# Full-size convolution matmuls, eight chunks in one loop turn, scatter by pairs and long rows at the end

## The chip, the cores and the metric

The kernel runs on one core of a Trainium2 chip. The metric is the device time of one execution in microseconds (us). Engines are named as the profile names them: PE (TensorE), PEld (its weight loads), DVE (VectorE), ACT (ScalarE), POOL (GpSimd), SP (SyncE, which only issues transfers here).

## What is computed

The reference is a Mamba layer, a layer norm, a mixture-of-experts layer in which each expert chooses its tokens, and a second layer norm, all in 32-bit floats. The input has 8 sequences of 2048 rows of 256 numbers, 16384 rows in all.

```python
proj = x @ W_in;  u, z = split(proj)                      # 256 -> 512 + 512
uc = silu(sum_k u[t - 3 + k] * conv_w[:, k] + conv_b)     # 4 taps, each channel by itself
dt_r, B, C = split(uc @ W_x);  dt = softplus(dt_r @ W_dt + b_dt)
h = exp(dt * A) * h + dt * uc * B                         # 16 states for each of 512 channels
y = sum_n h * C + uc * D;  x = layernorm(x + (y * silu(z)) @ W_out)
probs = softmax(rms_norm(x) @ router.T + bias)            # 16 experts, each takes its 1024 best rows
out.at[rows].add(gate * fc2(gelu(fc1(rows))))             # scaled by the sum of a row's gates
x = layernorm(x + out)
```

## The kernel before

There are three phases with a barrier after each: `mamba_phase`, `experts_phase` and `final_phase`.

**The scan phase** (`mamba_phase`) walks 32 chunks of 512 rows (`CH`), four to a sequence. Channels lie on partitions, 4 groups (`m`) of 128. A chunk has 16 steps, one for each state `n`. In a step POOL multiplies `dt * uc * B` into one of four buffers `h` (`drive`, L971), ACT makes `exp(dt * A)` for each group in one of two PSUM banks (`decay`, L659), DVE runs the recurrence over the 512 columns of a group (`scan`, L826), and PE turns the result over, 128 columns (`q`) at a time (`turn_h`, L439). Quarters 0 and 1 of it DVE adds into `yT` with the weight C (`add_h`, L842); quarters 2 and 3 ACT scales (`scale_h`, L669), and PE adds them up in `sum_ps` (`sum_h`, L449). `hT_ps` has one bank for ACT and one for DVE, so that a turn waits until the turn before it in its bank has been read. The turns of step n-1 run beside the scans of step n.

Beside the steps of chunk c runs the rest of the work: the output projection, norm and router of chunk c-1, the projections and step sizes of chunk c+1 and the input projection and convolution of chunk c+2. Its place is written out by hand in the tables `PE_AT`, `ACT_AT`, `DVE_AT` and `POOL_AT` (L18 to L27): 8.3 is the second gap of step 8. Each engine runs its list strictly in order. On PE a step is: `turn_h` 2, `turn_h` 0, the work at .0, `turn_h` 3, the work at .3, `sum_h`, `turn_h` 1, the work at .6. On ACT it is: `scale_h` 2, `decay` 2, .0, `scale_h` 3, `decay` 3, .3, `decay` 0 of the next step, .6, `decay` 1 of the next step, .8. On DVE: scans 0 and 1, .0, `add_h` 0, scan 2, .3, scan 3, `add_h` 1, `carry`, .6.

The side work on PE uses two PSUM banks (`f_ps`) in turn, in the order of the table (`bank`): a use waits until the last reader of its bank is through. Names that the text uses: `project_u` (L358), `convolve` (L373), `project_z` (L381), `project_x`, `turn_c`, `project_dt` (L405), `under` and `skip` (the term `uc * D`), `turn_y`, `output` (L468), `turn_xn` (L476), `route` (L483). The convolution is a matmul with a diagonal matrix for each tap. Before, it works in 64x64 quarters of PE on two groups at once: `W_in` and `conv_w` come with their columns regrouped, so that the two groups of a pair share their halves, and a call (one pair, one tap) issues four quarter matmuls into both banks. `silu_uc` and `silu_z` run back to back on ACT at 13.6 and need another activation table than `decay`.

The loop `chunks` has 4 chunks in a turn and 8 turns.

**The experts phase** goes through 16 experts. PE gathers the list of rows (`make_list`), runs `fc1` (L1363) and `fc2` (L1375); POOL fetches the rows (L1550) and adds 8 blocks of 128 result rows into `x1` in memory by indirect transfers (`scatter`, L1569). The results of an expert come in four pairs of blocks (`given`); `scatter` waits for all four.

**The final phase** takes 512 rows at a time in four buffers: SP loads (L1632), DVE takes the statistics, POOL the root, ACT scales (L1695) and issues the store (L1699). The line that places rows on partitions puts row `q * 128 + p` of a block on partition p, so a transfer moves runs of one row (1 KB).

Of the kernel before, what the change touches and what calls it, by code (L numbers as in the profile page):

```python
# [79 lines left out]
def mamba_phase(nc, d):  # L80
# [30 lines left out]
    order = []  # L111
    for _, _, j, name in uses:
        use, part = divmod(j, PARTS.get(name, 1))
        if part == 0:
            order += [(name, 2 * use), (name, 2 * use + 1)] if name == "conv" else [(name, use)]
# [3 lines left out]
    with ExitStack() as ctx:  # L119
# [206 lines left out]
        def _(pe):  # L326
# [1460 lines left out]
```

## Time and profile before

| | us |
|---|---|
| median of 3 runs (5213.54 to 5242.55) | 5219.6 |
| the profiled execution | 5212.99 |
| its span, first to last instruction | 5211.2 |
| start, up to the first scan | 92.1 |
| scan phase, first to last scan | 3783.8 |
| between the scans and the experts' stretch of full PE | 284.1 |
| experts, up to the last matmul records | 915.3 |
| last scatters and barrier | 23.7 |
| final phase | 112.2 |

Over the span PE was busy 4368.3 us (84%), DVE 3943.1 (76%), POOL 3823.3 (73%) and ACT 3406.1 (65%). In the rows below a line of the timeline or of the groups is: start, duration (groups: count, busy time, mean), engine, line, operation, output<-inputs, shape, and in brackets the idle time of the engine before it and what ended it. PE records overlap, since a matmul's end is modelled; the distance between two starts tells what one costs in a row. A 32-bit matmul has two records, a transpose one. A table of stretches gives the busy time of each engine in each, the granted TensorE clock (1.00 is 2.4 GHz, 0.5 is 1.2 GHz) and the use of the DMA engines.

### The profile page before, as it was taken

Reading aid. Unit: us, or ns where it says so; the run is one execution under the profiler, and the core shown is the slowest. Engines: PE = TensorE matmul, PEld = TensorE weight load, DVE = VectorE, ACT = ScalarE, POOL = GpSimd, SP = SyncE. Lnnn points to the kernel's source line nnn. Section 1 sums busy time; section 2 is a strip of 40 time slices with the busy share of each in tenths; the row PEclk is TensorE's granted clock in tenths of the full one; section 3 lists DMA queues with packets and bytes.
Section 4 is the critical chain, followed back from the end, with each engine's and each line's share of the span. In section 5 each row is a group of like instructions: output and inputs, shape, how many; then the busy total and the mean of one; then the engine's idle time right before and its main releaser. Section 6 shows DMA issues by size and latency. Waiting matters only on the chain. (4 is left out here: it accounts for less than half of the span.)

```text
span 5211.2 us, 81149 instructions
## 1 busy us (share of the span) xinstructions
PE 4368.3 (84%) x25822; PEld 2584.0 (50%) x25822; DVE 3943.1 (76%) x4983; ACT 3406.1 (65%) x5548; POOL 3823.3 (73%) x1388
## 2 busy tenths in 40 slices
PE   6888888888888888888888888888871499999990
PEld 3544454454544454454454444545541266666660
DVE  4889888888888988898888898889877633433325
ACT  5878787787778877887878787778760123332225
POOL 2888888888778888887878888888850177777753
PEclk9999999999999999998999999999995699999995
DMA  1111111111111111121111111111111133333328
GB/s 58 57 50 58 51 50 62 60 62 50 58 51 50 58 50 51 62 69 53 50 58 50 51 58 50 50 63 60 61 42 22 45 76 73 80 71 73 75 44 265
DMA packets 172985, 322.84 MB, mean 62 GB/s; under 512 B 36776, under 2 KB 142444, under 8 KB 151708
## 3 DMA queue, kind: packets, MB, share of 16 engines
q1 hardware_dynamic: 127004, 266.34, 15.3%
q0 software_dynamic: 28672, 34.69, 4.1%
q10 hardware_dynamic: 16896, 16.78, 0.9%
q8 instruction: 201, 3.29, 0.3%
q14 instruction: 212, 1.74, 0.1%
HBM read 246.28 MB, written 71.47 MB: 61 GB/s over the span
## 5 line engine op out<-in xcount | busy, mean ns | idle before, releaser
L971 POOL TENSOR_TENSOR sb_h<-sb_dtu,sb_b_row 128x2048 f32<-128x2048 f32 x512 | 2316.9, 4538 | 708.5 <-PE hT_ps L439 503.0
L826 DVE TENSOR_TENSOR_SCAN sb_h<-da_ps,sb_state,sb_h 128x512 f32<-128x512 f32 x1536 | 1898.8, 1270 | 188.3 <-ACT da_ps L659 184.0
L439 PEld LDWEIGHTS hT_ps<-sb_ident,sb_h 128*128 128x128 f32 x8208 | 924.1, 145 | 1280.6 <-issue 608.9
L439 PE MATMUL hT_ps<-sb_ident,sb_h 128*128 128x128 f32 x8208 | 1284.6, 289 | 321.9 <-ACT sb_chT L669 265.4
L659 ACT ACTIVATE da_ps<-sb_dt,sb_a_neg 128x512 f32<-128x512 f32 x2050 | 1404.8, 688 | 190.8 <-DVE sb_h L826 186.1
L669 ACT ACTIVATE sb_chT<-hT_ps,sb_cT 128x512 f32<-128x512 f32 x1026 | 700.4, 683 | 370.6 <-PE hT_ps L439 367.5
L842 DVE SCALAR_TENSOR_TENSOR sb_yT<-hT_ps,sb_cT,sb_yT 128x512 f32<-128x512 f32 x1026 | 755.9, 737 | 125.5 <-PE hT_ps L439 107.6
L826 DVE TENSOR_TENSOR_SCAN sb_h<-da_ps,sb_h 128x512 f32<-128x512 f32 x512 | 605.0, 1212 | 121.0 <-ACT da_ps L659 95.3
L449 PE MATMUL sum_ps<-sb_chT,sb_ident 64*64 64x512 f32 x4104 | 603.7, 658 | 109.8 <-ACT sb_chT L669 108.2
L1569 POOL DMA_INDIRECT rows_x<-sb_give,sb_idx x128 | 434.7, 3396 | 113.7 <-ACT sb_give L1434 74.5
L1375 PE MATMUL o_ps<-sb_w,sb_hT 128*128 128x256 f32 x2048 | 452.1, 380 | 0.0
L1363 PE MATMUL h_ps<-sb_xeT,sb_w 128*128 128x512 f32 x1024 | 442.1, 592 | 0.0
L1375 PEld LDWEIGHTS o_ps<-sb_w,sb_hT 128*128 128x128 f32 x2048 | 385.7, 190 | 52.3 <-issue 0.7
L1517 DVE TENSOR_TENSOR sb_yb<-o_ps,sb_b 128x512 f32<-128x512 f32 x64 | 44.3, 692 | 446.3 <-PE o_ps L1375 446.3
L1550 POOL DMA_INDIRECT sb_rows<-rows_table,sb_idx x128 | 125.2, 978 | 349.5 <-DVE sb_idx L1486 280.1
L1423 ACT ACTIVATE sb_hT<-h_ps,sb_b 128x512 f32<-128x512 f32 x256 | 184.2, 720 | 245.5 <-PE h_ps L1363 245.5
L1434 ACT ACTIVATE sb_give<-sb_yb,sb_gates 128x256 f32<-128x256 f32 x128 | 58.0, 500 | 433.1 <-DVE sb_yb L1517 433.1
L1363 PEld LDWEIGHTS h_ps<-sb_xeT,sb_w 128*128 128x128 f32 x1024 | 193.3, 190 | 237.2 <-issue 237.0
L381 PE MATMUL f_ps<-sb_xT,sb_w_in 128*128 128x512 f32 x528 | 258.9, 603 | 38.1 <-DVE sb_lg_wide L868 36.1
L373 PE MATMUL f_ps<-sb_u,sb_conv_d 64*64 64x512 f32 x2176 | 286.1, 610 | 5.0 <-ACT sb_uc L602 3.1
L449 PEld LDWEIGHTS sum_ps<-sb_chT,sb_ident 64*64 64x64 f32 x4104 | 124.4, 139 | 333.4 <-issue 325.1
L358 PE MATMUL f_ps<-sb_xT,sb_w_in 128*128 128x512 f32 x544 | 270.2, 602 | 19.5 <-DVE sb_d_diag L898 16.0
(172 smaller groups left out, 5224.3 us busy)
## 6 DMA issues: line engine op xcount, KB each, us to landing
sb_b_row<-b_rows SPq DMA_DIRECT2D x130, 1024.0 KB, 4.6
sb_w<-in_W SPq DMA_DIRECT2D x32, 1024.0 KB, 6.3
rows_table<-sb_row SPq DMA_DIRECT2D x33, 544.0 KB
sb_xT<-in_xT SPq DMA_DIRECT2D x34, 512.0 KB, 4.1
sb_xk<-in_x SPq DMA_DIRECT2D x33, 512.0 KB, 4.3
rows_x<-sb_xk SPq DMA_DIRECT2D x33, 512.0 KB
sb_x_f<-rows_x SPq DMA_DIRECT2D x32, 512.0 KB, 5.2
out<-sb_out_f ACTq DMA_DIRECT2D x32, 512.0 KB, 5.6
```

The lines of the kernel that those rows point to most:

```text
L358: mm = pe.matmul(front("u", m), w_in[:, k, m * P:(m + 1) * P], xT[:, slot, k, :], start=k == 0, stop=k == KD - 1, skip_group_check=True)
L373: mm = pe.matmul(out[part * HP:(part + 1) * HP, :], conv_d[rows, m, k, rows], u[rows, m, k:k + CH], start=k == 0, stop=k == TAPS - 1, skip ...
L439: t = pe.transpose(hT_ps[:, 0 if q in ON_ACT else 1, m * P:(m + 1) * P], h[:, slot, m, q * P:(q + 1) * P], ident[:])
L449: mm = pe.matmul(sum_ps[block * HP:(block + 1) * HP, half, :], ident[rows, rows], chT[rows, block, :], start=False, stop=last, skip_group_ ...
L659: act.activation(da_ps[:, m % 2, :], dt[:, slot, m, :], ACT.Exp, scale=a_neg[:, m, n:n + 1]).then_inc(decayed.sem, 1)
L669: act.activation(chT[:, q - 2, :], hT_ps[:, 0, :], ACT.Copy, scale=cT[:, slot, q, n:n + 1]).then_inc(scaled.sem, 1)
L826: dve.tensor_tensor_scan(h[:, n % 4, m, :], da_ps[:, m % 2, :], h[:, n % 4, m, :], before, ALU.mult, ALU.add).then_inc(scanned.sem, 1)
L842: dve.scalar_tensor_tensor(yT[:, slot, q, :], hT_ps[:, 1, :], cT[:, slot, q, n:n + 1], yT[:, slot, q, :], ALU.mult, ALU.add).then_inc(adde ...
L971: pool.tensor_tensor(h[:, n % 4], dtu[:, slot], b_row[:, n // GN % 2, n % GN, :].unsqueeze(1).to_broadcast([P, M, CH]), ALU.mult).then_inc ...
L1363: mm = pe.matmul(h_ps[:, n % 2, 0:HW], w1[:, par, k, f * P:(f + 1) * P], xeT[:, par, k, hf * HW:(hf + 1) * HW], start=k == 0, stop=k == KD ...
L1375: mm = pe.matmul(o_ps[:, n % 2, q % 2, :], hT[:, f, q * P:(q + 1) * P], w2[:, par, f, :], start=f == 0, stop=f == FT - 1)
L1569: pool.indirect_dma_start(out=d["x1"], out_offset=bass.IndirectOffsetOnAxis(ap=idx[:, par, q:q + 1], axis=0), in_=give[:, par, q, :], in_o ...
```

## The change

The convolution's matmul takes a whole group: `convolve` is called for each of 4 groups and 4 taps and issues one 128x128 matmul over 512 columns, each group with its own bank and its own waits. The regrouping of `W_in` and `conv_w` on the host goes. The tables hold 16 places for the convolution in place of 8, and most other places have moved. A turn of the loop has 8 chunks (4 turns); the parity of buffers and the start of a sequence (`j % SEQ`) stay as they were. `scatter` waits for each pair of blocks by itself. In the final phase partition p of a block holds rows 4p to 4p+3, so that a transfer moves runs of 4 KB.

```diff
-PE_AT = dict(x=(0.0, 0.0, 0.3, 0.6), c=1.6, dt=(2.0, 2.0, 2.6, 3.6), under=(1.0, 1.3), y=(2.3, 3.0, 3.3, 4.3),
-             out=(4.6, 4.6, 5.3, 5.6), u=(5.6, 6.0, 6.0, 6.3, 6.6, 7.0, 7.3, 7.3), conv=(8.0, 8.0, 8.3, 8.6, 9.6,
-             10.3, 10.6, 11.0), xn=(11.6, 12.3), route=12.6, logits=15.6, z=(13.0, 13.3, 13.6, 13.6, 14.0, 14.0,
-             15.0, 15.0), skip=(14.3, 15.3))
-ACT_AT = dict(sum=(0.6, 0.8), x=1.3, c=1.6, dt=(2.0, 2.3, 2.8, 3.6), exp=(3.3, 4.3, 4.6, 5.3), ln=5.8, halo=2.8,
-              u=(6.3, 6.8, 7.3, 7.3), conv=(8.8, 9.3, 11.3, 11.6), silu=13.6, x1=(6.3, 7.8, 8.0, 9.3), row=(7.6,
-              8.3, 10.0, 10.8), xn=(11.3, 12.3), z=(13.3, 13.8, 14.3, 15.6), skip=(14.6, 15.6), exps=14.8,
-              logits=15.8, probs=15.8)
-DVE_AT = dict(gate=(2.6, 3.0, 3.6, 4.0), add=(5.3, 6.0), norm=6.0, logits=13.6, probs=15.6)
-POOL_AT = dict(dt=(9, 9, 12, 12, 13, 15), root=8)
+PE_AT = dict(x=(0.0, 0.3, 0.3, 0.6), c=1.6, dt=(1.6, 2.0, 2.3, 3.0), under=(1.0, 1.3), y=(2.6, 3.0, 3.6, 4.3),
+             out=(4.3, 5.3, 5.6, 5.6), u=(6.0, 6.0, 6.0, 6.3, 6.6, 7.0, 7.0, 7.3), conv=(7.6, 8.0, 8.3, 8.6, 8.6,
+             9.0, 9.3, 9.6, 10.0, 10.3, 10.6, 10.6, 11.0, 11.0, 11.3, 11.6), xn=(12.0, 12.0), route=12.3,
+             logits=14.6, z=(12.6, 12.6, 13.0, 13.0, 13.3, 13.6, 14.0, 14.3), skip=(14.6, 14.6))
+ACT_AT = dict(sum=(0.6, 1.0), x=1.0, c=1.6, dt=(1.8, 2.3, 2.6, 3.3), exp=(3.0, 3.3, 4.6, 5.6), ln=5.8, halo=0.8,
+              u=(6.3, 6.6, 7.0, 7.6), conv=(9.6, 10.3, 11.3, 11.8), silu=12.6, x1=(6.8, 6.8, 7.3, 9.0), row=(7.6,
+              9.6, 10.6, 11.0), xn=(12.0, 12.3), z=(12.8, 13.3, 13.8, 14.6), skip=(14.6, 14.8), exps=13.8,
+              logits=15.8, probs=15.3)
+DVE_AT = dict(gate=(2.6, 3.3, 4.0, 4.0), add=(5.6, 6.0), norm=6.0, logits=12.6, probs=14.0)
+POOL_AT = dict(dt=(10, 10, 11, 12, 13, 15), root=8)
...
+    ROUND = 2 * SEQ
...
-            with eng.Fori(0, NCH // SEQ) as i:
-                for j in range(SEQ):
-                    body(Count(i, SEQ, j), j)
+            with eng.Fori(0, NCH // ROUND) as i:
+                for j in range(ROUND):
+                    body(Count(i, ROUND, j), j % SEQ)
...
-            def convolve(g, pair, k):
+            def convolve(g, m, k):
                 if k == 0:
...
-                for half in range(2):
-                    rows = slice(half * HP, (half + 1) * HP)
-                    out = front("conv", 2 * pair + half)
-                    for part in range(2):
-                        m = 2 * pair + part
-                        mm = pe.matmul(out[part * HP:(part + 1) * HP, :], conv_d[rows, m, k, rows], u[rows, m, k:k + CH],
-                                       start=k == 0, stop=k == TAPS - 1, skip_group_check=True)
...
+                    bank("conv", g, m, [(halo_put, g, None), (u_copied, g, m)])
+                mm = pe.matmul(front("conv", m), conv_d[:, m, k, :], u[:, m, k:k + CH],
+                               start=k == 0, stop=k == TAPS - 1, skip_group_check=True)
...
-                    wait(pool, given, (e + 1) * PAIRS)
-                    pool.sem_inc(waited, 1)
+                        pool.sem_inc(waited, 1)
                     for q in range(KT):
+                        if q % 2 == 0:
+                            wait(pool, given, e * PAIRS + (q // 2 + 1))
+                            pool.sem_inc(waited, 1)
...
-            return t.rearrange("(c q p) d -> c p q d", q=Q, p=P)[c.value()]
+            return t.rearrange("(c p q) d -> c p q d", q=Q, p=P)[c.value()]
```

## Rows read from the trace of the kernel before

**Rows 1.** Stretches of the span: the scan phase and the final phase

```profile
core 0: us, PE busy (x) PEld busy (x) DVE busy (x) ACT busy (x) POOL busy (x), PEclk, DMA share, GB/s
92.10:3875.90 3783.80, 3312.68 (x19988) 1876.94 (x19987) 3346.11 (x4156) 3012.80 (x4891) 3093.64 (x957) 0.96 0.16 55
...
5099.00:5211.20 112.20, 0.00 (x0) 0.00 (x0) 65.95 (x321) 66.34 (x128) 32.24 (x32) 0.50 0.90 299
```

**Rows 2.** Waits of DVE in the scan phase: total us, times, longest

```profile
DVE sb_h L826 <- ACT da_ps L659: 279.3, 191, 18.0
DVE sb_yT L842 <- PE hT_ps L439: 105.7, 154, 1.8
DVE sb_h L826 <- issue: 22.9, 7, 3.4
```

**Rows 3.** Stretches of chunk 9: steps 0-2, 3-6, 7-11 and 12-15

```profile
1153.00:1173.50 20.50, 20.25 (x127) 11.58 (x126) 19.13 (x22) 16.54 (x32) 14.27 (x4) 1.00 0.37 133
1173.50:1205.50 32.00, 28.86 (x160) 18.47 (x159) 29.51 (x43) 24.60 (x37) 21.24 (x13) 0.95 0.08 34
1205.50:1237.50 32.00, 27.54 (x194) 12.44 (x192) 30.79 (x35) 26.16 (x45) 31.72 (x9) 1.00 0.10 34
1237.50:1269.00 31.50, 25.81 (x150) 15.27 (x150) 25.95 (x33) 26.97 (x43) 30.50 (x8) 0.95 0.17 51
```

**Rows 4.** The same stretches of chunk 10: steps 0-2 and 12-15

```profile
1269.00:1292.00 23.00, 22.98 (x126) 12.77 (x125) 19.20 (x23) 16.38 (x32) 13.71 (x4) 0.85 0.36 119
...
1356.50:1391.50 35.00, 28.91 (x151) 17.89 (x150) 26.04 (x32) 26.97 (x43) 30.46 (x8) 0.85 0.16 46
```

**Rows 5.** Convolution matmuls (groups), and 64 full-size matmuls in a row (timeline)

```profile
L373 PE MATMUL f_ps<-sb_u,sb_conv_d 64*64 64x512 f32 x2176 | 286.1, 610 | 5.0 <-ACT sb_uc L602 3.1 <-ACT sb_u L595 1.9
...
5020.08 27.63 PE L1363 MATMUL h_ps<-sb_xeT,sb_w 128*128 128x512 f32 x64
```

**Rows 6.** Timeline of PE: two calls of the convolution and what follows, step 8

```profile
1212.68 1.95 PE L373 MATMUL f_ps<-sb_u,sb_conv_d 64*64 64x512 f32 x16
1214.56 0.66 PE L439 MATMUL hT_ps<-sb_ident,sb_h 128*128 128x128 f32 x4
```

**Rows 7.** Timeline of PE in step 12: second `turn_xn`, and `route`

```profile
1239.81 1.03 PE L476 MATMUL f_ps<-sb_ident,sb_row 128*128 128x128 f32 x4
...
1243.47 1.86 PE L483 MATMUL f_ps<-sb_w_r,sb_xnT 128*128 128x16 f32 x16
```

**Rows 8.** Timeline of ACT and of DVE around the silu

```profile
1249.97 1.28 ACT L607 ACT_TABLE_LOAD   x1
...
1256.29 0.69 ACT L659 ACTIVATE da_ps<-sb_dt,sb_a_neg 128x512 f32<-128x512 f32 x1
...
1257.02 1.28 DVE L826 TENSOR_TENSOR_SCAN sb_h<-da_ps,sb_state,sb_h 128x512 f32<-128x512 f32 x1 [4.37 <-ACT da_ps L659]
```

**Rows 9.** Timeline of ACT and of DVE at the end of step 6

```profile
1204.25 0.60 ACT L685 ACTIVATE sb_xk<-sb_xk,sb_shift,sb_scales 128x256 f32<-128x256 f32 x1 [1.39 <-POOL sb_scales L1014]
...
1205.47 1.28 DVE L826 TENSOR_TENSOR_SCAN sb_h<-da_ps,sb_state,sb_h 128x512 f32<-128x512 f32 x1 [0.94 <-ACT da_ps L659]
```

**Rows 10.** Timeline of PE at the start: the second pair's convolution of chunk 0

```profile
31.88 3.67 PE L373 MATMUL f_ps<-sb_u,sb_conv_d 64*64 64x512 f32 x32 [1.55 <-ACT sb_uc L602]
```

**Rows 11.** Timeline of POOL: first and last scatter of the last expert

```profile
5077.79 1.55 POOL L1569 DMA_INDIRECT rows_x<-sb_give,sb_idx  x1 [41.25 <-ACT sb_give L1434]
...
5090.83 1.56 POOL L1569 DMA_INDIRECT rows_x<-sb_give,sb_idx  x1 [0.30 <-issue]
```

**Rows 12.** Two blocks of ACT in the final phase

```profile
5122.49 2.07 ACT L1695 ACTIVATE sb_out_f<-sb_x_f,sb_shift_f,sb_rstd_f 128x256 f32<-128x256 f32 x4 [0.82 <-DVE sb_shift_f L1661]
...
5125.37 2.07 ACT L1695 ACTIVATE sb_out_f<-sb_x_f,sb_shift_f,sb_rstd_f 128x256 f32<-128x256 f32 x4 [0.81 <-DVE sb_shift_f L1661]
```

**Rows 13.** Transfers of 512 KB, us to landing: runs of 4 KB, then 1 KB

```profile
sb_xT<-in_xT SPq DMA_DIRECT2D x34, 512.0 KB, 4.1
sb_xk<-in_x SPq DMA_DIRECT2D x33, 512.0 KB, 4.3
```

More of the change, by code:

```diff
@@ L100, in mamba_phase @@
     assert NCH % SEQ == 0 and SEQ == 4
+    ROUND = 2 * SEQ
+    assert NCH % ROUND == 0
     TURN = (2, 0, 3, 1)
@@ L110, in mamba_phase @@
     PARTS = dict(x=M, u=KD, conv=TAPS, z=KD, out=2)
[L111 to L115, printed above, removed]
+    order = [(name, j // PARTS.get(name, 1)) for _, _, j, name in uses if j % PARTS.get(name, 1) == 0]
     assert len(order) % 2 == 0
@@ L361, in project_u @@
                     mm.then_inc(u_made.sem, 1)
-            def convolve(g, pair, k):
+            def convolve(g, m, k):
                 if k == 0:
-                    bank("conv", g, 2 * pair, [(halo_put, g, None), (u_copied, g, 2 * pair + 1)])
-                    bank("conv", g, 2 * pair + 1)
-                    pe.sem_inc(pe_waited, 1)
-                for half in range(2):
-                    rows = slice(half * HP, (half + 1) * HP)
-                    out = front("conv", 2 * pair + half)
-                    for part in range(2):
-                        m = 2 * pair + part
-                        mm = pe.matmul(out[part * HP:(part + 1) * HP, :], conv_d[rows, m, k, rows], u[rows, m, k:k + CH],
-                                       start=k == 0, stop=k == TAPS - 1, skip_group_check=True)
-                    if k == TAPS - 1:
-                        mm.then_inc(conv_made.sem, 1)
+                    bank("conv", g, m, [(halo_put, g, None), (u_copied, g, m)])
+                mm = pe.matmul(front("conv", m), conv_d[:, m, k, :], u[:, m, k:k + CH],
+                               start=k == 0, stop=k == TAPS - 1, skip_group_check=True)
+                if k == TAPS - 1:
+                    mm.then_inc(conv_made.sem, 1)
             def project_z(f, slot, m, k):
@@ L495, in _ @@
                     project_u(first, 0, m, k)
-            for pair in range(M // 2):
+            for m in range(M):
                 for k in range(TAPS):
-                    convolve(first, pair, k)
+                    convolve(first, m, k)
             for m in range(M):
@@ L506, in _ @@
                     project_u(first + 1, 1, m, k)
-            for pair in range(M // 2):
+            for m in range(M):
                 for k in range(TAPS):
-                    convolve(first + 1, pair, k)
+                    convolve(first + 1, m, k)
             for m in range(M):
@@ L1720, in host_layout @@
     a["xT"] = xT
-    a["W_dt"], a["W_out"] = g["W_dt"], g["W_out"]
-    paired = np.arange(DI).reshape(DI // (2 * P), 2, 2, P // 2).transpose(0, 2, 1, 3).reshape(DI)
-    a["W_in"] = np.concatenate([g["W_in"][:, :DI][:, paired], g["W_in"][:, DI:]], axis=1)
+    a["W_in"], a["W_dt"], a["W_out"] = g["W_in"], g["W_dt"], g["W_out"]
     w_x = np.zeros((DI, DP + R), np.float32)
@@ L1727, in host_layout @@
     a["W_r"] = np.ascontiguousarray(g["router_weight"].T)
-    a["conv_w"], a["A_log"] = np.ascontiguousarray(g["conv_w"][paired]), g["A_log"]
+    a["conv_w"], a["A_log"] = g["conv_w"], g["A_log"]
     for n in ("conv_b", "b_dt", "D_param"):
```

## The prediction

> **What bounds the kernel now.** I read the stretches of the span first. The scan phase is 3783.8 of 5211.2 us, 118.2 us for each of 32 chunks; DVE is busy 3346.1/32 = 104.6 us of that and PE 3312.7/32 = 103.5 [rows 1]. Neither engine is full, so the next view is the waits. DVE idles 13.7 us in a chunk. The largest wait, for `decay` on ACT, is (279.3 - 18.0)/32 = 8.2 us of it (18.0 is the one wait before the first scan), and 105.7/32 = 3.3 us is for turns from PE; seven waits of 22.9/7 = 3.3 us end with no event of another engine, one behind each turn of the loop [rows 2]. The timeline tells what the ACT wait is. The two silu and their two table loads hold ACT from 1249.97 to 1256.29, 6.3 us, and two banks of `decay` cover only part of it: DVE stands 4.37 us [rows 8]. Another 0.94 us comes from `make_x1`, which waits 1.39 us on ACT for POOL's root, with the next `decay` queued behind it [rows 9].
>
> Third, a chunk cut into four. In steps 0-2 PE is busy 20.25 of 20.5 us, in steps 7-11 DVE 30.79 of 32.0, in steps 12-15 neither [rows 3]. The same cut of chunk 10 is 2.5 us longer in steps 0-2 and 3.5 us in steps 12-15, at a granted clock of 0.85 in place of 1.00 and 0.95 [rows 3, 4]. DVE's busy time is the same in both. So part of the 118.2 us is TensorE at 1.2 GHz: in chunk 10 PE fell to it after thin work (32-row matmuls with `turn_h` in steps 1-2, waits with small `turn_xn` and `route` in step 12).
>
> In the final phase the DMA engines are busy 0.90 of 112.2 us, PE not at all [rows 1].
>
> **The change part by part.** The sum is made against the profiled execution, 5213.0 us, which is 1.8 us more than its span and 6.6 us under the median of 5219.6; I take the changed kernel's median to lie like the profiled run.
>
> *Convolution in steps 7-11.* Quarters took 286.1/34 = 8.4 us in a chunk. After, 4 groups x 4 taps x 2 records of 128x512 at 27.63/64 = 0.43 us are 13.8 us: +5.4 us of PE [rows 5]. The Trainium skill (TensorEngine Tiling, Theoretical Speedup and Key Properties) speaks against the change: four 64x64 tiles work at once, though a change of mode drains the engine. Four at once without a drain would be 6.9 us a chunk, and the change +6.9; the trace has two calls and their way back to a transpose at 1214.56 - 1212.68 = 1.88 us, against 1.72 for four full records, so a part of the gain was already lost [rows 5, 6]. PE is busy 27.5 us of the 32.0 of these steps at full clock [rows 3]; with 5.4 more and one `turn_xn` (about 0.5) gone it needs 32.4, just over DVE's 30.8. Cover is there, but all of it is used. Taken +0.7 us; bounds 0 and +5.4 (no bubble can be filled).
>
> *Step 12.* Both `turn_xn` come at 12.0 and `route` at 12.3, which waits for both copies. When `turn_h` 3 is through, ACT has `scale_h` 3, `decay` 3 and the second copy to do, three operations of 0.69 with their waits, so PE stands about 3 us. Queued behind it are `sum_h` and `turn_h` 1, for which `add_h` 1 on DVE waits; before, `sum_h` and `turn_h` stood between [rows 7]. But the silu now starts at 12.6, one step earlier, and ACT needs for that only scan 2 of step 12, not `add_h` 1. DVE's wait for PE, some 2.2 us by this count, then lies inside ACT's 6.3 us, and the 4.37 us wait shrinks to about 2.6. Step 15 loses all its side work on PE, step 14 gets it. For steps 12-15 I take 0; bounds -1.5 (of the 5.5 us that DVE idles there [rows 3], all but the 4.37, and a little of that) and +3.0 (PE's wait in full).
>
> *Steps 0-6.* `make_x1` moves to 6.8, behind the POOL root: -0.9 us [rows 9]. `project_dt` starts at 1.6, so that step 1 grows and step 2 shrinks; two gates stand at 4.0, and `output` waits for both. I can't tell these two apart from nothing and take -0.3 for them: -1.2 us together, bounds -3 and +1.
>
> Sum for a chunk: +0.7 + 0 - 1.2 = -0.5 us, x 32 = **-16**. The earlier `halo`, `row` and `exps` have slack on ACT; POOL's two `dt` steps move from 9 to 10 in a stretch in which POOL is full (31.72 of 32.0) [rows 3], its total there unchanged and its reader DVE later than before, so 0. SP's queue waits for `project_z`, done earlier, and for `probs`, from 15.8 to 15.3: 0.
>
> *Turns.* Seven waits at a turn become three: 4 x 3.3 = **-13** [rows 2]. A fall of the clock behind a turn would add to it, at most 3.5 us each [rows 3, 4]: bound -27; the other bound is 0, if the pause only let late engines catch up.
>
> *Start.* A pair of chunk 0 takes 3.67 us on PE and would take 16 x 0.43 = 6.9: +3.2 for each of 4 pairs in the start, all ahead of the first scan, +12.9 [rows 5, 10]. The second pair's wait for two copies, 1.55 us, goes, as each group waits for its own bank; twice makes -3.1, and the first group starts a little earlier. Taken **+8**, bounds 0 and +13.
>
> *Scatter.* For the last expert the first of 8 scatters starts when its fourth pair is given, and they start 13.04/7 = 1.86 us apart [rows 11]. With a wait for each pair only the last two are left then: 6 x 1.86 = **-11**; bound 0. For the other experts PE covers all of it.
>
> *Final phase.* Unhindered, ACT takes 5125.37 - 5122.49 = 2.88 us for a block, 92 us for 32, of 112.2 [rows 1, 12]; so no transfer can save over some 12 us. Runs of 4 KB land 512 KB in 4.1 us, of 1 KB in 4.3 [rows 13]: 5% of a stretch that is 0.90 DMA, **-5**; bounds 0 and -12. By the Trainium skill (DMA: Bandwidth & Descriptors, Specifications) runs of 512 bytes are enough for full rate, and the sum would be 5 us higher; the rows show a small gain.
>
> Sum: 5213 - 16 - 13 + 8 - 11 - 5 = **5176**, given as 5175. The scan term's own bounds are -4.5 and +9.4 us a chunk; ends that all its parts reach together are unlikely, and I take -1.5 and +0.7, so 5120 to 5215 for this case.
>
> **The rivals.** *Two waits one after the other (slower).* Place: step 12. If ACT comes to the silu only after DVE is released, because `decay` 3 or the copy is late, PE's 3 us and the whole 4.37 us add up: 32 x 3 = +96, **5270**. It decides from the point at which `add_h` 1 of step 12 ends later than the silu's start. For it: PE loses nearly all its reserve ahead of that step, so it comes late to it. Against it: ACT's next `decay` needs only scan 2.
>
> *The clock stays up (faster).* PE's work in steps 7-11 is fuller, and one `project_dt` (32 rows) moves from step 2 to step 1. If PE no longer falls in steps 0-2 and 12-15, the mean chunk loses what it stands over chunk 9, 2.2 us, and the rest of that chunk's own falls, some 0.8 by its 0.95 [rows 1, 3]: 32 x 3 = -96 in place of -16, **5096**. Against it: the new wait before `route` is thinner than what stood there.
>
> *It does not do what it says.* The scan keeps its time, the pause at a turn is only moved, the DMA term is nothing: 5213 - 11 + 8, **5210**.
>
> **How the numbers follow.** Forecast 0.50, two waits 0.25, clock 0.20, nothing 0.05. The range 5085 to 5280 takes in the forecast's whole spread and the centre of both rivals, with a little room for their sizes; left out are the outer parts of both, under 0.2. A measurement here tells about 0.5%, 26 us, from no change. Faster by more than that (under 5187 against the profiled run): two thirds of the forecast, 0.34, and the clock, 0.20: 0.54. Slower by more (over 5239): most of the two-waits case, 0.21, and 0.01 of the forecast: 0.22. Within: 0.24.
>
> **What would show it.** PE busy in the scan phase up by some 5 us a chunk; steps 7-11 near 32.7 us with PE near full; the silu wait of DVE near 2.6 us, with a wait for PE of 2 us just ahead of it (5 us or more with the silu wait unchanged is the first rival); granted clock of the scan phase over 0.96 for the second. Three waits without a releaser in place of seven. First scan at 100 us. Last scatter two blocks behind the last pair, final phase near 107 us. I am wrong if chunks at full clock differ from 116 us by more than 2, or if the falls of the clock move.

## The result, and the profile after

The changed kernel takes **5038.0 us** (median, 5035.8 to 5052.2; before beside it 5221.9), a ratio of 0.9648, 95% interval 0.9614 to 0.9682. Forecast was 5175, with a range from 5085 to 5280: the direction was right, the size too small by 137 us. The profiled execution took 5052.2 us (span 5050.4), the slowest of its four, as the one of the kernel before, 5213.0, was its fastest: the traces hold 161 of the 184 us between the medians, and 14 of the miss of 137 lie between the profiled execution and the median.

The stretches of the changed kernel: scan phase, last scatters with the barrier, final phase (columns as in [rows 1]).

```profile
99.38:3729.00 3629.62, 3357.86 (x18966) 1939.42 (x18966) 3339.36 (x4159) 3026.81 (x4895) 3093.05 (x957) 0.98 0.17 57
4928.60:4941.50 12.90, 0.31 (x2) 0.00 (x0) 0.69 (x1) 0.91 (x2) 3.11 (x2) 0.59 0.25 29
4941.50:5050.40 108.90, 0.00 (x0) 0.00 (x0) 65.80 (x321) 66.67 (x128) 32.25 (x32) 0.50 0.85 308
```

The start is 99.4 us (92.1 before), the last scatters 12.9 (23.7), the final phase 108.9 (112.2), all near their terms. The runs below agree on the last two: from PE's last matmul to the final phase's first load it is 23.7 to 23.8 us in the four kernels with the old scatter and final phase (before, conv_only, x1_new, dt_full) and 12.4 to 12.6 in the other 16, and the final phase is 112.1 to 112.8 against 107.3 to 112.0. The miss is the **scan phase: 3629.6 us in place of 3783.8**, -154 where the terms gave -29 (-16 for the chunks, -13 for the turns). DVE's busy time there is the old one (3339 and 3346); in chunks 5 to 30 its idle time fell from 13.8 to 8.7 us a chunk. PE's rose by only 45 us, 1.4 a chunk, where the full convolution adds 5.4: the granted clock went from 0.96 to 0.98 [rows 1], and the rest of PE's work became shorter.

Waits of DVE in the scan phase (total us, times, longest), of the changed kernel and then one more of the kernel before:

```profile
DVE sb_yT L833 <- PE hT_ps L430: 193.3, 139, 5.7
DVE sb_h L817 <- ACT da_ps L650: 82.3, 163, 19.4
DVE sb_h L817 <- POOL sb_h L962: 7.5, 3, 2.5
...
DVE sb_yT L833 <- issue: 3.0, 3, 1.0
```

```profile
DVE sb_yT L842 <- issue: 7.6, 7, 1.7
```

Against [rows 2], the wait for `decay` fell from 279.3 to 82.3 us (19.4 of it ahead of the first scan), the wait for turns rose from 105.7 to 193.3. At a turn of the loop DVE waits twice, ahead of a scan and ahead of an `add_h`: seven turns cost 22.9 + 7.6 us before, three cost 7.5 + 3.0 now (the scan's wait is put down to POOL's `drive` here). So the waits at turns went from 30.5 to 10.5 us. Chunk 9, cut as in [rows 3]:

```profile
1128.11:1148.91 20.80, 20.60 (x134) 12.12 (x134) 19.47 (x25) 16.25 (x29) 17.06 (x5) 1.00 0.41 132
1148.91:1179.35 30.44, 27.18 (x148) 17.14 (x147) 29.29 (x42) 24.69 (x37) 20.20 (x13) 0.94 0.10 36
1179.35:1210.71 31.36, 31.28 (x161) 16.02 (x159) 30.84 (x38) 25.81 (x44) 29.67 (x8) 1.00 0.09 34
1210.71:1241.13 30.42, 26.23 (x157) 15.85 (x155) 25.63 (x34) 27.80 (x45) 30.19 (x8) 0.94 0.19 53
```

In steps 7-11 PE is now busy 31.28 of 31.36 us, and the stretch is still 0.6 us shorter than before. Steps 12-15 lost 1.1 us. Step 12 on PE, ACT's silu beside it being at 1215.73 to 1222.06, and on DVE (timelines):

```profile
1212.29 0.60 PE L430 MATMUL hT_ps<-sb_ident,sb_h 128*128 128x128 f32 x4
1215.14 1.96 PE L474 MATMUL f_ps<-sb_w_r,sb_xnT 128*128 128x16 f32 x16 [2.25 <-ACT sb_xnT L685]
1217.03 1.84 PE L440 MATMUL sum_ps<-sb_chT,sb_ident 64*64 64x512 f32 x8
1218.80 1.11 PE L430 MATMUL hT_ps<-sb_ident,sb_h 128*128 128x128 f32 x4
```

```profile
1220.04 0.75 DVE L833 SCALAR_TENSOR_TENSOR sb_yT<-hT_ps,sb_cT,sb_yT 128x512 f32<-128x512 f32 x1 [3.88 <-PE hT_ps L430]
...
1222.78 1.28 DVE L817 TENSOR_TENSOR_SCAN sb_h<-da_ps,sb_state,sb_h 128x512 f32<-128x512 f32 x1 [0.23 <-ACT da_ps L650]
```

PE waits 2.25 us for the second copy, falls to 1.2 GHz behind that wait in every chunk, and DVE waits 3.88 us for `turn_h` 1. The silu runs beside all of it, and DVE then waits 0.23 us for `decay`, against 4.37 before [rows 8]. So it is ACT, by a little, and not PE that ends this stretch.

For the comparisons below, the mean length of each step (first scan to next first scan, chunks 5 to 30, us, worked out from the scans' starts):

```
step   before  after  conv16  x1_old  tail_old  head_old  route_alone  dt_full
0-1     13.58  13.24   13.57   13.23    13.54     13.31      13.23      13.60
2        8.93   7.64    8.90    8.06     8.00      7.66       8.08       7.31
3        7.50   6.69    7.71    6.68     6.62      7.22       6.74       7.22
4        7.11   8.11    7.29    8.31     8.12      6.76       8.43       6.69
5        7.41   6.62    7.56    6.62     6.62      7.61       6.62       7.37
6        9.57   8.65    9.57    9.57     8.65      8.55       8.64       9.58
7-11    31.98  31.39   31.72   31.24    31.39     31.92      31.38      31.98
12       6.74  10.71    6.08   11.49     6.08     10.99       6.03       6.86
13       7.09   7.18    6.87    7.64     8.39      7.52      13.40       7.04
14      11.00   6.49   12.18    6.49     9.89      6.49       7.07      10.87
15       7.53   6.44    7.51    6.44     7.22      6.43       6.72       7.54
```

### The profile page after: what moved, and what is told of

It reads as the page before. It is cut to its first block and busy times, and to the rows that moved or that the text cites. A ratio compares the mean times of both kernels' runs of the same rounds, so it can differ in the third digit from the quotient of the medians.

```text
span 5050.4 us, 78864 instructions
## 1 busy us (share of the span) xinstructions
PE 4431.1 (88%) x24734; PEld 2656.0 (53%) x24734; DVE 3935.7 (78%) x4983; ACT 3420.4 (68%) x5548; POOL 3802.7 (75%) x1388
## 5 line engine op out<-in xcount | busy, mean ns | idle before, releaser
L430 PE MATMUL hT_ps<-sb_ident,sb_h 128*128 128x128 f32 x8208 | 1222.8, 281 | 86.8 <-ACT sb_chT L660 36.6
L440 PE MATMUL sum_ps<-sb_chT,sb_ident 64*64 64x512 f32 x4104 | 588.5, 643 | 62.5 <-ACT sb_chT L660 58.3
L364 PE MATMUL f_ps<-sb_u,sb_conv_d 128*128 128x512 f32 x1088 | 536.3, 593 | 0.0
L1562 POOL DMA_INDIRECT rows_x<-sb_give,sb_idx x128 | 414.8, 3240 | 71.0 <-issue 41.6
L1354 PEld LDWEIGHTS h_ps<-sb_xeT,sb_w 128*128 128x128 f32 x1024 | 193.3, 190 | 237.2 <-issue 237.0
L459 PE MATMUL f_ps<-sb_w_out,sb_sz 128*128 128x256 f32 x1056 | 252.6, 388 | 50.2 <-DVE sb_sz L839 50.2
L356 PE MATMUL f_ps<-sb_xT,sb_w_in 128*128 128x512 f32 x544 | 266.4, 605 | 19.0 <-DVE sb_d_diag L889 16.6
```

What stands on the lines that cost most here:

```text
L356: mm = pe.matmul(front("u", m), w_in[:, k, m * P:(m + 1) * P], xT[:, slot, k, :], start=k == 0, stop=k == KD - 1, skip_group_check=True)
L364: mm = pe.matmul(front("conv", m), conv_d[:, m, k, :], u[:, m, k:k + CH], start=k == 0, stop=k == TAPS - 1, skip_group_check=True)
L430: t = pe.transpose(hT_ps[:, 0 if q in ON_ACT else 1, m * P:(m + 1) * P], h[:, slot, m, q * P:(q + 1) * P], ident[:])
L440: mm = pe.matmul(sum_ps[block * HP:(block + 1) * HP, half, :], ident[rows, rows], chT[rows, block, :], start=False, stop=last, skip_group_ ...
L1354: mm = pe.matmul(h_ps[:, n % 2, 0:HW], w1[:, par, k, f * P:(f + 1) * P], xeT[:, par, k, hf * HW:(hf + 1) * HW], start=k == 0, stop=k == KD ...
L1562: pool.indirect_dma_start(out=d["x1"], out_offset=bass.IndirectOffsetOnAxis(ap=idx[:, par, q:q + 1], axis=0), in_=give[:, par, q, :], in_o ...
```

## The experiments

All runs in one view. Ratios are to the kernel before on the same chip, with 95% intervals; that kernel's median was 5219.5 to 5233.3 us there, so a difference in us between two rows can be off by up to 14 us. Falls are how often the granted clock goes from 2.4 to 1.2 GHz in 32 chunks, and the last column is the time at 1.2 GHz in the scan phase, both from the clock record in the trace.

| kernel | median us | ratio | scan phase | falls, steps 2-4 | falls, 12-15 | us at 1.2 GHz |
|---|---|---|---|---|---|---|
| before | 5221.9 | 1 | 3783.8 | 28 | 32 | 324 |
| changed | 5038.0 | 0.9648 (.9614-.9682) | 3629.6 | 8 | 32 | 157 |
| conv_only | 5353.3 | 1.0252 (1.0214-1.029) | 3903.2 | 34 | 14 | 253 |
| conv16 | 5222.1 | 0.9996 (.9975-1.0017) | 3804.2 | 32 | 35 | 379 |
| quarter_after | 5036.6 | 0.9641 (.9617-.9665) | 3623.3 | 10 | 32 | 164 |
| half_array | 5142.3 | 0.9846 (.9823-.9869) | 3725.0 | 21 | 27 | 191 |
| turn4 | 5055.4 | 0.9684 (.9658-.9709) | 3639.3 | 7 | 32 | 157 |
| turn16 | 5030.7 | 0.9619 (.9599-.9638) | 3612.5 | 8 | 32 | 147 |
| x1_old | 5119.8 | 0.981 (.9784-.9836) | 3700.4 | 19 | 32 | 266 |
| x1_new | 5188.5 | 0.9927 (.9901-.9953) | 3758.3 | 22 | 36 | 283 |
| tail_old | 5082.4 | 0.9736 (.9711-.976) | 3657.0 | 9 | 14 | 96 |
| head_old | 5068.6 | 0.9704 (.9679-.9729) | 3656.9 | 5 | 33 | 178 |
| both_old | 5094.9 | 0.9752 (.9736-.9768) | 3669.4 | 11 | 18 | 123 |
| route_later | 5148.0 | 0.9858 (.9833-.9882) | 3724.8 | 29 | 32 | 249 |
| route_alone | 5140.2 | 0.9839 (.9822-.9855) | 3721.5 | 28 | 31 | 215 |
| dt_full | 5140.5 | 0.9835 (.9807-.9862) | 3711.6 | 0 | 32 | 140 |
| pool_old | 5049.2 | 0.9647 (.9623-.9672) | 3626.4 | 9 | 32 | 157 |
| quarter_dt_t16 | 5062.9 | 0.9686 (.9658-.9714) | 3646.3 | 4 | 33 | 191 |
| after_dt_t16 | 5067.9 | 0.9706 (.9681-.9731) | 3646.8 | 4 | 33 | 191 |
| after_dt_t32 | 5049.3 | 0.966 (.9644-.9676) | 3633.9 | 10 | 32 | 184 |

### The convolution

**conv_only**, the kernel before with it alone:

```diff
                 for half in range(2):
-                    rows = slice(half * HP, (half + 1) * HP)
-                    out = front("conv", 2 * pair + half)
-                    for part in range(2):
-                        m = 2 * pair + part
-                        mm = pe.matmul(out[part * HP:(part + 1) * HP, :], conv_d[rows, m, k, rows], u[rows, m, k:k + CH],
...
+                    m = 2 * pair + half
+                    mm = pe.matmul(front("conv", m), conv_d[:, m, k, :], u[:, m, k:k + CH],
...
```

> The kernel before with one part of the change alone: the convolution's matmuls are full 128x128 ones (a call issues two of them, one for each group of the pair), in the old eight places, with the old tables, turns, scatter and final phase. Theory A (the 154 us come from the moved places, not from the form of the convolution): PE has 5.4 us more in steps 7-11 and covers it there, the start costs 8 us more, the falls of the clock in steps 0-2 and 12-15 stay: 5215 to 5260 us, granted clock of the scan phase near 0.96. Theory B (the fuller convolution keeps TensorE's clock up): the falls behind it, in steps 12-15 above all, go, and steps 0-2 of the next chunk with them: 5060 to 5130 us, clock 0.98 or more. Theory C (the longer turn does it): nothing changes, 5220 us.

5353.3 us, slower by 131. PE in step 8 of chunk 9:

```profile
1264.05 3.60 PE L370 MATMUL f_ps<-sb_u,sb_conv_d 128*128 128x512 f32 x8
1267.49 0.60 PE L436 MATMUL hT_ps<-sb_ident,sb_h 128*128 128x128 f32 x4
1267.93 1.88 PE L370 MATMUL f_ps<-sb_u,sb_conv_d 128*128 128x512 f32 x4
```

Two calls in one gap are 3.44 us where quarters take 1.88 [rows 6]; steps 8 to 11 grow by 4.8 us, and 12 and 13 give 0.8 back. The falls in step 12 became rarer (21 before, 7 here), as theory B had it, but the two steps became only 0.8 us of a chunk shorter. All three theories were too fast.

**conv16**, the same matmuls in the changed kernel's 16 places with their copies, all other places (but for one copy of `turn_xn`, at 11.8) and the turns as before, with the changed scatter and final phase:

```diff
-... conv=(8.0, 8.0, 8.3, 8.6, 9.6, 10.3, 10.6, 11.0), ...
+... conv=(7.6, 8.0, 8.3, 8.6, 8.6, 9.0, 9.3, 9.6, 10.0, 10.3, 10.6, 10.6, 11.0, 11.0, 11.3, 11.6), ...
```

> The kernel before with the full-size convolution in the changed kernel's 16 places (7.6 to 11.6, with its copies on ACT), the first transpose's copy at 11.8 in place of 11.3, and the changed scatter and final phase (-14 us together); every other place, and four chunks in a turn, as before. Theory A (the crowding of two full matmuls in a call made the run with the convolution alone slow, and the other places carry the gain): steps 7-11 within 0.6 us of before, falls of the clock as before (250 to 330 us at 1.2 GHz in the scan phase): 5190 to 5240 us. Theory B (the evenly spread full convolution holds the clock up): under 200 us at 1.2 GHz, 5060 to 5140 us.

5222.1 us, no difference in all: scatter and final phase bring some 14 us, and the start (+5.5) and the scan phase (+20) take them back, with more time at 1.2 GHz than before. Steps 7-11 are 31.7 us, 0.3 under before. The places hide the full convolution's 5.4 us whole; a gain they don't make of it.

**quarter_after**, the changed kernel with quarters, in the old eight places (`convolve`, its calls and the host's regrouping as before):

> The changed kernel with the convolution alone undone: 64x64 quarters for a pair of groups in the old eight places (8.0 to 11.0), W_in and conv_w regrouped; every other new place, the eight chunks in a turn, scatter and final phase stay. Theory A (moved places): as the changed kernel or a little less, since PE has 5.4 us less a chunk and the start 7 us less: 5015 to 5045 us. Theory B (the fuller convolution keeps the clock up): falls of the clock come back in most chunks and time at 1.2 GHz goes from 157 us toward 324: 5090 to 5160 us.

5036.6 us, the changed kernel's time. Theory A holds from both sides: neither the full matmuls nor their spread carry the gain. Against the quarters, the full ones cost 0.2 us a chunk in steps 7-11 (31.39 and 31.17) and 8.9 us in the start.

**half_array**, the changed kernel with each convolution matmul as two diagonal quarters:

```diff
-                mm = pe.matmul(front("conv", m), conv_d[:, m, k, :], u[:, m, k:k + CH], ...)
...
+                for half in range(2):
+                    rows = slice(half * HP, (half + 1) * HP)
+                    mm = pe.matmul(front("conv", m)[rows, :], conv_d[rows, m, k, rows], u[rows, m, k:k + CH], ...)
```

> The changed kernel in which each 128x128 matmul of the convolution becomes two 64x64 ones on the diagonal quarters of the array, one group at a time, in the same 16 places; the zeros off the diagonal are left out, so the result is the same. PE's instructions in steps 7-11 take about the same time but use half the array. Theory A (places): 5030 to 5060 us, like the changed kernel. Theory B, in the form that it is how much of the array the convolution uses that holds the clock: falls of the clock as in the kernel before, 5090 to 5160 us. If the two diagonal quarters run side by side, PE's busy time there drops by up to 6.9 us a chunk, and the time is that of the run with quarters for a pair.

5142.3 us: theory B's time, for another reason. No fall stands in steps 7-11 here either. The timelines of PE, of this kernel and then of the changed one, show what is dear:

```profile
1206.64 1.08 PE L367 MATMUL f_ps<-sb_u,sb_conv_d 64*64 64x512 f32 x4
1207.64 0.66 PE L433 MATMUL hT_ps<-sb_ident,sb_h 128*128 128x128 f32 x4
1208.23 1.08 PE L367 MATMUL f_ps<-sb_u,sb_conv_d 64*64 64x512 f32 x4
```

```profile
1186.50 1.02 PE L364 MATMUL f_ps<-sb_u,sb_conv_d 128*128 128x512 f32 x2
1187.36 0.60 PE L430 MATMUL hT_ps<-sb_ident,sb_h 128*128 128x128 f32 x4
1187.80 1.02 PE L364 MATMUL f_ps<-sb_u,sb_conv_d 128*128 128x512 f32 x2
```

From convolution to turn it is 1.00 us against 0.86, from turn to convolution 0.59 against 0.44: each change between 64x64 and 128x128 costs 0.14 to 0.15 us. A call of half_array also has twice the matmuls; that this isn't what costs follows from the kernel before, whose two calls with sixteen records are no more than 0.16 us over the 1.72 of four full records [rows 6]. PE had no reserve for it (31.28 of 31.36); steps 8 to 11 grow by 2.3 us, and the falls in steps 2-4 and longer steps 12 and 13 add to it.

### The turns of the loop

**turn4**: `ROUND = SEQ` in the changed kernel; **turn16**: `ROUND = 4 * SEQ`.

> The changed kernel with four chunks in a turn of the loop in place of eight, all else as in it. The prediction's term: four more waits of 3.3 us, +13 us, and up to +27 if the clock falls behind each: 5050 to 5065 us. Rival: the pause only lets late engines catch up, so nothing: 5035 to 5042 us. If the turn were what carries the 154 us (theory C), it would give 5150 us or more.

> The changed kernel with 16 chunks in a turn of the loop in place of 8. Four chunks in place of eight cost 17 us for four more turns, 4.3 us each. If each turn costs the same, two fewer are worth 9 us: 5025 to 5033 us. If the longer loop body costs something of its own (its code has to come from memory once in a turn), 5036 us or more.

5055.4 and 5030.7 us: by the medians four more turns cost 17 us and two fewer bring 7, 4.3 and 3.7 us a turn; by the ratios it is 19 and 15, 4.7 and 7.6. So a turn's price is known to some 4 to 8 us, near the term's 3.3 or over it. turn16 has the lowest median of all runs; its interval overlaps that of the changed kernel.

### make_x1

**x1_old** is the changed kernel with the old places, **x1_new** the kernel before with the new ones:

```diff
-... x1=(6.8, 6.8, 7.3, 9.0), ...
+... x1=(6.3, 7.8, 8.0, 9.3), ...
```

> The changed kernel with make_x1 back at 6.3, 7.8, 8.0 and 9.3 in place of 6.8, 6.8, 7.3 and 9.0, all else as in it. The prediction's term: 0.94 us a chunk on DVE, +30 us, 5060 to 5075, step 6 at 9.6 us in place of 8.65. Rival: ACT's wait for the root is only moved and something else is late in step 6 or 7 anyway: 5035 to 5045 us.

> The kernel before with make_x1 alone at the new places 6.8, 6.8, 7.3 and 9.0. By the prediction's term: step 6 shorter by 0.9 us, -30 us, 5185 to 5195. By what undoing it in the changed kernel cost (82 us, of which step 6 is 30 and longer falls of the clock the rest): -50 to -85 us, 5135 to 5170. If the wait only moves to another place of ACT: 5210 to 5225 us.

5119.8 us, +82, and 5188.5, -34, the prediction's term in the old kernel and far over it in the new one. Step 6 moves by 0.9 to 1.0 us in both, the term. In x1_old steps 2 to 4 grow by 0.6 us more, with 19 falls in place of 8, and steps 12 and 13 by 1.24, which the clock makes too. The two steps of chunk 9, of x1_old and of the changed kernel:

```profile
1219.81:1239.19 19.38, 17.13 (x86) 10.47 (x85) 13.06 (x19) 16.68 (x21) 19.38 (x6) 0.82 0.01 2
```

```profile
1210.71:1228.49 17.78, 15.52 (x86) 9.27 (x85) 13.03 (x18) 16.61 (x21) 17.78 (x5) 0.90 0.01 2
```

The instructions are the same, the clock 0.82 and 0.90. From chunk 3 on, where the fall began about 6.0 us or later behind the first scan of step 12, it was the short one (27 of 29 chunks of the changed kernel, 17.8 us for both steps); where it began earlier, the long one (24 of 29 in x1_old, 19.4 us). `make_x1` is nowhere near step 12; what it can have moved is the moment at which the step comes. That this moment decides is argued from these counts, and no run sets it alone.

### The places of steps 0-5 and of steps 12-15

**tail_old**, **head_old** and **both_old** put one or both back in the changed kernel (the tail with the first copy of `turn_xn` at 11.8, the head with `project_u` in steps 5 to 7), for instance on PE:

```diff
-... xn=(12.0, 12.0), route=12.3, logits=14.6, z=(12.6, 12.6, 13.0, 13.0, 13.3, 13.6, 14.0, 14.3), skip=(14.6, 14.6)
+... xn=(11.6, 12.3), route=12.6, logits=15.6, z=(13.0, 13.3, 13.6, 13.6, 14.0, 14.0, 15.0, 15.0), skip=(14.3, 15.3)
```

> The changed kernel with the places of steps 12-15 put back: both transposes of the norm's rows apart (11.6 and 12.3), the router at 12.6, z and skip from 13.0 to 15.3, silu at 13.6, logits and probabilities later. Theory A1 (the earlier silu takes in PE's wait, and side work drawn out of step 15 ends its long step: 1.55 us of the 4.8 us a chunk by the mean step lengths): +30 to +65 us, 5070 to 5105. Theory A0 (the prediction's 0 for these steps, the gain lies in steps 0-6): 5035 to 5050 us. Where the falls of TensorE's clock go with these places: from one at step 12 in every chunk to falls in two thirds of them, as before the change.

> The changed kernel with the places of steps 0-5 put back: project_x, project_dt, turn_y, output, the start of project_u on PE; their copies, exp and halo on ACT; gates and adds on DVE. By the mean step lengths these steps give 1.8 us of the 4.8 us a chunk, with the falls of the clock in step 2 going from 22 to 2 chunks. Theory A1 (these places end the falls in step 2): falls in step 2 or 4 in 20 chunks or more again, +50 to +70 us, 5090 to 5110. Theory D (the falls in step 2 are a late effect of what PE did in steps 12-15 of the chunk before, so that the new tail ended them): falls stay few, +0 to +25 us, 5040 to 5065.

> The changed kernel with the places of steps 0-5 and of steps 12-15 both put back. Each alone cost 31 and 44 us. If they are independent: 5038 + 31 + 44, so 5100 to 5125 us. If each alone keeps the clock up in steps 2 to 4 and only both together let it fall there as before (22 chunks of 32): 30 to 60 us more, 5140 to 5175 us.

+44, +31 and +57 us: A1 for the tail, 4 us over D for the head, and both_old under either theory. The tail's places are worth 0.76 us a chunk in steps 12-15 (31.58 and 30.82) although tail_old has the least time at 1.2 GHz of all. There it is not the clock: DVE idles 5.9 us in these steps, 3.0 of it for `decay` and 1.5 for POOL's `drive`, against 5.4 in the changed kernel, 4.1 of it for PE. Another 0.6 us of tail_old stand in steps 0-6. Of head_old's 1.3 us a chunk only 0.2 stand in steps 0-6; 0.5 are in steps 7-11, and 0.6 in steps 12 and 13, where 14 falls are long against 5. With the old head, `project_dt` at its old place, only five falls stand in steps 2-4: its place does not make them. The parts do not add (57, not 75), and both together still fall in 11 chunks, not in 28. conv16, which has besides the old `make_x1` with its neighbours and the shorter turn, falls there in 32.

### PE's wait in step 12

**route_later** has `route=12.6`. **route_alone** has that, and `project_z` behind it (13.0 to 14.3, on ACT from 13.3), and DVE's logits at 13.0.

> The changed kernel with the router's matmuls at 12.6 in place of 12.3, so that sum_h and turn_h 1 of step 12 no longer stand behind PE's wait for the second copy. If the wait lies inside the silu's 6.3 us on ACT, as the prediction has it, DVE only waits for ACT in place of PE, and the time stays: 5025 to 5050 us, step 12 shorter and step 13 longer by the same. If the two waits add up (the prediction's first rival), it is faster by up to 3 us a chunk: 4940 to 5000 us. TensorE's fall in step 12 should become rarer, as the wait has less ahead of it.

> The changed kernel with the router at 12.6 and project_z wholly behind it (13.0 to 14.3, its copies on ACT from 13.3), so that the banks keep their order and no use of a bank waits for a copy behind the silu, and DVE takes the logits at 13.0. If PE's wait at 12.3 lies inside the silu's 6.3 us: 5025 to 5055 us, DVE's wait for turns in step 12 goes to decay on ACT. If it adds to the silu: 4940 to 5000 us. If the banks were not why the run with the router at 12.6 was slow: 5100 us or more again.

5148.0 and 5140.2 us, slower by 110 and 102; none of route_later's theories had that, and only the last of route_alone's. In route_later, `project_z` waits 100.7/31 = 3.2 us for a bank whose copy stands behind the silu. In route_alone it does not, and yet (PE, then DVE, chunk 9; the silu with its table loads holds ACT from 1234.65 to 1240.95):

```profile
1237.07 1.88 PE L372 MATMUL f_ps<-sb_xT,sb_w_in 128*128 128x512 f32 x4
1242.31 0.66 PE L430 MATMUL hT_ps<-sb_ident,sb_h 128*128 128x128 f32 x4 [3.36 <-ACT sb_chT L660]
```

```profile
1241.69 1.28 DVE L817 TENSOR_TENSOR_SCAN sb_h<-da_ps,sb_state,sb_h 128x512 f32<-128x512 f32 x1 [4.71 <-ACT da_ps L650]
...
1248.54 0.75 DVE L833 SCALAR_TENSOR_TENSOR sb_yT<-hT_ps,sb_cT,sb_yT 128x512 f32<-128x512 f32 x1 [2.12 <-PE hT_ps L430]
```

PE runs out of work at 1238.95, in the middle of the silu, waits 3.36 us for `scale_h` behind it, falls to 1.2 GHz there, and is late once ACT is back: DVE waits 4.71 us for ACT and then 2.12 for PE. That is the mechanism of the prediction's first rival, two waits one after the other, here in the other order, and in the kernel without the wait in step 12. With `route` at 12.3 PE waits ahead of the silu, and `sum_h`, `turn_h` and project_z are left to run beside it.

### The 32-row matmuls

**dt_full**, the kernel before with zero rows ahead of W_dt, so that `project_dt` reads all 128 rows:

```diff
-                pe.matmul(out, w_dt[DP:DP + R, m * P:(m + 1) * P], rest[DP:DP + R, :], ...)
+                pe.matmul(out, w_dt[:, m * P:(m + 1) * P], rest[:], ...)
...
```

> The kernel before with project_dt over 128 rows in place of 32: W_dt comes with 96 zero rows ahead of its 32, and the matmul reads all of project_x's 128 result rows. The number of matmuls, their columns and their places are the same, and so is the result. Theory E (the falls of the clock in steps 2 to 4 follow the thin 32-row matmuls there): these falls go, and with 7.0 us of a chunk at 1.2 GHz there, at some 0.37 us lost for each, it is faster by 2.3 us a chunk: 5130 to 5170 us. Rival (the falls come from the waits around them or from the chunk's end, whatever the rows): falls stay in 20 chunks or more, 5205 to 5230 us.

5140.5 us (1.65% by the ratio, 86 us), theory E's time. Steps 0-2 of chunk 10; the call in step 2 of that chunk, and the matmuls as a group, each of this kernel and then of the one before:

```profile
1256.90:1277.10 20.20, 19.98 (x130) 11.92 (x128) 19.17 (x22) 16.23 (x32) 13.71 (x4) 1.00 0.43 135
```

```profile
1270.78 1.88 PE L405 MATMUL f_ps<-sb_rest,sb_w_dt 128*128 128x512 f32 x4
```

```profile
1282.96 2.59 PE L405 MATMUL f_ps<-sb_rest,sb_w_dt 32*128 32x512 f32 x4
```

```profile
L405 PE MATMUL f_ps<-sb_rest,sb_w_dt 128*128 128x512 f32 x264 | 133.0, 606 | 1.7 <-ACT sb_dt L638 1.7
```

```profile
L405 PE MATMUL f_ps<-sb_rest,sb_w_dt 32*128 32x512 f32 x264 | 155.3, 691 | 1.6 <-ACT sb_dt L638 1.6
```

The stretch is 20.20 us at 1.00, where it was 23.0 at 0.85 [rows 4]; all 28 falls in steps 2-4 are gone, and steps 2 to 4 are 2.3 us shorter. More rows cost no time here, and the clock stays up. In the kernel before the clock record has the fall of chunk 10 at 1284.20, 1.2 us into the 32-row call. The 28 are of two kinds: ahead of the 22 in step 2 PE had no idle time over 10 ns in 14 us; ahead of the six in step 4 it had waits of 0.5 to 1.6 us.

### POOL's steps, and candidates

**pool_old**: `POOL_AT = dict(dt=(9, 9, 12, 12, 13, 15), root=8)` in the changed kernel.

> The changed kernel with POOL's two dt steps back at 9, 9, 12, 12, 13, 15 in place of 10, 10, 11, 12, 13, 15. The prediction took 0 for it: 5030 to 5050 us. If the drive for steps 13 and 14 comes late again behind two pieces of dt work in step 12 and DVE waits for it outside the silu: +0.5 to +2 us a chunk, 5055 to 5105 us.

5049.2 us, at the changed kernel's ratio: nothing, as predicted.

**quarter_dt_t16** joins quarters (first call at 7.6), 128 rows and 16 chunks in a turn; **after_dt_t16** and **after_dt_t32** have the changed kernel's convolution, 128 rows, and 16 or all 32 chunks in a turn.

> A candidate that joins what the runs point to: the changed kernel with the convolution in 64x64 quarters for a pair (first call at 7.6, the others at 8.0 to 11.0), project_dt over 128 rows, and 16 chunks in a turn. Against 5036.6 us with the quarters alone: step 8 shorter by 0.5 us a chunk (-16), the few falls left in steps 2 to 4 gone (-3 to -10), two turns fewer (-9): 4995 to 5015 us. If step 11 gives back what step 8 saves and the turns cost the same: 5025 to 5040 us.

> The changed kernel with its own full-size convolution, 16 chunks in a turn and project_dt over 128 rows: the candidate before without its quarters and without the convolution's moved first call. If the eight falls left in step 3 are of the thin matmuls too, they go: 3 to 15 us under the 5031 us of 16 chunks alone, 5015 to 5028 us. If the moved call of the convolution was not what made the other candidate slow, but the 128 rows: 5045 to 5070 us.

> The same with all 32 chunks in one turn of the loop. If each turn costs the 4 us that four, eight and 16 chunks in a turn show, the last wait between two turns is worth 3 to 5 us: 5010 to 5025 us. If a body of that length costs something of its own, slower than the run with 16 chunks.

5062.9, 5067.9 and 5049.3 us, all slower than turn16, which differs from after_dt_t16 by the 128 rows alone (some 40 us). The falls of steps 2 and 3 did go; 4, 4 and 10 stand in step 4, all behind waits of PE of 1.5 to 1.7 us. But the fall in step 12 became the long one in 18, 19 and 12 of 32 chunks, against 2 in turn16, with steps 12 and 13 at 19.4 us in place of 17.7: for after_dt_t16 17 x 1.7 = 29 of the 34 us by which its scan phase is longer. The moved call was not the cause. What gains some 86 us in the kernel before is a loss here.

## Why the prediction was wrong

**The terms that held.** Start +8 (measured +7.3), scatter -11 (-10.8), final phase -5 (-3.3), a turn's own price of 3.3 us (3.3 by the steps beside a turn of the changed kernel, 4 to 8 by turn4 and turn16), POOL 0 (pool_old), `make_x1` -0.9 us a chunk (-0.92 in step 6). The bound of 12 us on the final phase does not follow from its own numbers, which leave 112.2 - 92 = 20; nothing else hangs on it. The silu: DVE's wait for PE lies inside it, as forecast, and grew to take nearly all of it (3.88 and 0.23 us in place of 2.2 and 2.6), as `route`, `sum_h` and `turn_h` behind PE's wait ran at 1.2 GHz.

**The step that failed** is the scan chunk's sum, -0.5 us (-0.9 with the turns). By the mean steps it is -5.3, and by the whole phase 154/32 = -4.8. It let TensorE's falls to 1.2 GHz stay as they were and put what would become of them into a rival alone; the time at 1.2 GHz went from 324 to 157 us. Its parts:

- *Steps 0-6*, forecast -1.2, measured 54.10 to 50.95, -3.15, of which 0.34 stand in steps 0-1, where the turns show. The places of `project_dt`, gates and `output` stood at -0.3, since I could not tell them from nothing, and for the places alone that was near: put back they cost 0.2 us in these steps (head_old). But steps 2 to 5 gave 1.9, with 8 falls in place of 28. The rows for it were there: chunk 10's steps 0-2 at 0.85 [rows 4]. dt_full shows that the falls there cost 2.3 us a chunk, which is near the 2.2 that I gave the second rival, and that the 32-row matmuls are behind them.
- *Steps 7-11*, forecast +0.7 from PE's 32.4 us, measured -0.6, with PE at 31.28. The bounds 0 and +5.4 were both seen: conv16 is at the lower end, conv_only near the upper. Spread over 13 gaps the extra work was covered but for 0.2 us (quarter_after); two calls in one gap were not. The -0.6 comes with the head's places, `project_u` among them: with the old ones these steps are 31.92 us again (head_old).
- *Steps 12-15*, forecast 0, measured -1.54, at the bound of -1.5. tail_old gives 0.76 of it to the places. DVE's wait ahead of the first scan behind a turn has another 0.5 (22.9 and 7.5 us over 32 chunks). The remaining 0.3 I can't divide.
- *Turns*, forecast -13, bound -27 with a fall behind each. The falls were there: the kernel before fell to 1.2 GHz in step 15 ahead of each of its seven turns, for 6.8 us, and every run with the old tail falls there ahead of each turn (3.4 or 6.8 us); the changed kernel does not. The last step before a turn and the first one behind it were together 6.0 us longer than elsewhere and are 3.3 us longer now, which is 42 us for seven turns and 10 for three, -32. They are part of the steps above.

**The rivals.** *Two waits* did not come, but its mechanism exists: route_alone has it, with 4.71 and 2.12 us, from the point at which PE runs out of work inside the silu. *The clock stays up* was half true: falls in steps 2-4 went from 28 to 8, those in steps 12-15 stayed at 32, but the seven in step 15 went and step 12 now has one in each chunk, under the silu. Its fault was the reason, "PE's work in steps 7-11 is fuller": conv16 has that work and more time at 1.2 GHz than before; quarter_after hasn't, and keeps the gain. So the convolution, after which the change is named, did not make it faster; the direction of the forecast came from its other terms. And I set it against the forecast's other gains, as if they excluded each other; they came together, and the range ended too high.

**Open.** Why the new places leave eight falls in steps 2-4 and the old ones 28 is not settled. It is no single place: head_old has five, tail_old nine, both_old 11, x1_old 19. What the runs show is that the same instructions fall or not, and long or short, by when they come. The changed kernel's chunks are nearly of one length (112.7 to 113.0 us for chunks 9 to 11, against 116.0 to 122.5), so that each meets the clock as the last did; that this is why it does well is argued, not shown. So a single place that is undone can't be priced alone: `make_x1` is worth 34 us in the old kernel and 82 in the new one.

## What to carry to other kernels

Where PE falls to 1.2 GHz in some repeats of the same instructions, cost each change twice, with the falls and without, and let the range hold both beside all other gains. Ask of each wait what the waiting engine has left for the next long hold of another engine: a wait ahead of the silu was cheaper than one behind it. Before a matmul is packed into quarters, count the changes of shape around it (0.14 to 0.15 us each here), and whether PE bounds that stretch at all.

## What the runs showed of the hardware

- PE fell from 2.4 to 1.2 GHz in a stretch in which it was busy 22.98 of 23.0 us [rows 4], 1.2 us into a call of matmuls over 32 rows; over 128 rows, three quarters of them zeros, they take no longer (606 ns in the mean against 691, some of these at 1.2 GHz), and dt_full has no fall in steps 2-4 of 32 chunks. The Trainium skill (TensorE: Matmul & The Clock Gate, Why this matters for your kernels) warns of idle gaps between bursts of matmuls; the 22 falls in step 2 had no such gap ahead of them, so the measurement adds a cause.
- A change between 64x64 and 128x128 matmuls cost 0.14 to 0.15 us each way (half_array). The Trainium skill (TensorEngine Tiling (Array Packing), Key Properties) says that a change of mode drains the engine and gives no figure; the price agrees with that, and the drain itself no run shows.
- A long fall in step 12 made steps 12 and 13 1.6 us longer than a short one (19.4 and 17.8 us). In chunk 9 the short one lies under the silu, since DVE's last wait there is for ACT; what no fall at all would bring no run shows, as each chunk of the changed kernel has one.
- With the old places of steps 12-15 PE fell in step 15 ahead of every turn of the loop (seven of seven in the kernel before, three of three in tail_old). With the new ones it fell there at none of three turns in the changed kernel and none of seven in turn4, which has three falls in step 0 behind a turn in their place; head_old has one of three.
